# Labels of the path's blocks: a predicated copy within each row's line in place of a minimum and a maximum

## The chip, the cores and the metric

The program runs on one core of a Trainium2 chip. The metric is the device time in microseconds (us) of one execution. Five engines work side by side, each through its own list of instructions, and meet at semaphores: TensorE (PE: matmuls), VectorE (DVE), ScalarE (ACT), GpSimd (POOL) and SyncE (SP, which here only starts transfers).

## The reference, cut to what matters

The inputs are x and a context, each of shape (4, 256, 128), in fp32. First the context's rows are aligned to the rows of the normed x by dynamic time warping: a 256 x 256 table of distances, the costs R by a recurrence over it, and the cheapest path traced back from the last corner. At a tie the path prefers the diagonal, then up, then left.

```python
aligned = expand(ctx, layernorm(x))      # for each batch, as follows
D = pairwise_euclidean(small, large)
R[i, j] = D[i, j] + min(R[i-1, j], R[i, j-1], R[i-1, j-1])
(i, j) from (255, 255) back:  argmin of R[i-1, j-1], R[i-1, j], R[i, j-1]
expanded[j] += small[i]                  # along the path
x = x + tanh(g_xattn) * aligned
x = x + tanh(g_ffn) * moe(layernorm(x))
```

The second step, `moe`, is a mixture of 8 experts (128 to 336 to 128, silu gate) with a softmax router; for each token a small actor network says how many of the best experts count.

## The kernel before, in words

Everything is written out by hand, engine by engine, with explicit semaphores; no scheduler changes the order.

The path is looked for from both ends, so that there are 8 problems (2 directions x 4 batches) of 128 rows x 256 columns. A **sweep** over 142 steps on VectorE computes the costs (`sweep_step`, L877 to L884). For each cell two signs are kept on the way, as +1 or -1 in fp16: plane 0 says whether the step is not to the left, plane 1 whether up is better than the diagonal. They go through DRAM, so that then each of 128 partitions holds one **block** of 8 rows x 256 columns of one problem (8 problems x 16 blocks), in `masks`.

The **label loop** (L905 to L920 of before) is run by VectorE over the 8 rows of all blocks at once. A label of a column, a number between 0 and 1 that grows with the column, says in which column a path that is in this column now would leave the block at the other side. `lab` holds 257 labels a line (the first is 0). Each row makes a new line from the last: `lab_t` is the minimum of the label from above (`src[1:257]`) and the sign of plane 1; `lab_e` is the maximum of that and the label from the diagonal (`src[0:256]`). For a sign of +1 the label from above is left, for -1 that of the diagonal. A scan along the columns (L918) then takes over the left neighbour's label wherever plane 0 says so. Each instruction waits for the one before (`link`), and from row 1 on also for ScalarE's copy of that row's signs (`copied`; `copy_signs`, L695 to L697). The last scan counts `labels_ready`.

ScalarE makes the sign copies, with a `move_low` (part of the weights' split, L654) behind each, and then four long copies `by_token` (L711, L712) into `upsum` and `turned`. From these GpSimd makes `exit2` in two instructions (L553, an addition, once `labels_ready` stands too; L558, a multiplication).

TensorE has, ahead of its wait for `labels_ready`, the split of the weights (`weight_low`, L1247, L1248) and the matmuls that put x into the sums (L1269). Then come 15 maps (L1275), one for each block border; from these VectorE finds the entry of each block, one after the other (L930). Behind the last map stand 12 warm-up matmuls on zeros (`warm_up`, L1159), and behind them the matmul that hands the entries to the partitions (L1280). Now VectorE follows the path through the 8 rows of each block (L946, L951, L941; it waits for `exit_ready` first), TensorE adds up the context's rows (L1290, L1291), and the second norm and the experts follow (L1307 to L1309, VectorE L1065 and L1079, ScalarE L742 and L748).

Of the kernel before, what the change touches and what calls it, by code (L numbers as in the profile page):

```python
# [22 lines left out]
BATCH, ROWS, DIM = 4, 256, 128  # L23
EXPERTS, INNER, MAX_K, ACTOR = 8, 336, 6, 50
P = 128
# [3 lines left out]
PROBLEMS = DIRS * BATCH  # L29
# [13 lines left out]
BLOCK = 8  # L43
# [31 lines left out]
LABEL = 1.0 / 1024  # L75
# [26 lines left out]
def slot_of(lane):  # L102

    return lane % NEIGHBOURS * APART + lane // NEIGHBOURS
# [93 lines left out]
H_BLOCK, H_LABEL, H_TWICE, H_TWICE2, H_TWICE4, H_EXIT = 0, 128, 384, 640, 896, 1152  # L198
# [2 lines left out]

def build(nc, x_tok, ctx_t, ctx_blk, gates, w_gu, w_down, w_heads, b_a1, w_choice,
          const32, const16, const_meet, dist_dram, sign_dram, score_dram, out):
    F32, F16, F32R, U32 = mybir.dt.float32, mybir.dt.float16, mybir.dt.float32r, mybir.dt.uint32
    ALU, ACT, AX = mybir.AluOpType, mybir.ActivationFunctionType, mybir.AxisListType

    with ExitStack() as stack:
        def sb(name, shape, dtype=F32):
            return stack.enter_context(nc.sbuf_tensor(name, shape, dtype))

        def sem(name):
            return stack.enter_context(nc.semaphore(name))
# [3 lines left out]
        c16 = sb("c16", [P, H_WIDTH], F16)  # L216
# [30 lines left out]
            return alignment.enter_context(nc.sbuf_tensor(name, shape, dtype))  # L247

        masks = sb("masks", [P, LANES, BLOCK, LANE_COLS, 2], F16)
        lab = sb("lab", [P, 2, ROWS + 1], F16)  # L250
        ctxb = sb("ctxb", [P, BLOCK, DIM])
        ctx_part = sb("ctx_part", [P, BLOCK, DIM], F32R)
        ctx_hi = sb("ctx_hi", [P, BLOCK, BATCH, DIM], F32R)
# [27 lines left out]
        upsum = sb("upsum", [P, BLOCK, ROWS], F16)  # L281
        lab_t = sb("lab_t", [P, ROWS], F16)
        lab_e = sb("lab_e", [P, ROWS], F16)
# [7 lines left out]
        signs = sb("signs", [P, BLOCK, 2, ROWS], F16)  # L291
# [52 lines left out]
        copied = sem("copied")  # L344
# [5 lines left out]
        up_label_ready, upsum_ready = sem("up_label_ready"), sem("upsum_ready")  # L350
        labels_ready, map_psum, entries_ready = map(sem, ("labels_ready", "map_psum", "entries_ready"))
# [26 lines left out]
        def map_at(i):  # L378

            return bank[i // 2 % MAP_BANKS][0:PROBLEMS, (i % 2) * ROWS:(i % 2 + 1) * ROWS]  # L380
# [215 lines left out]
        def _(sc):  # L596
# [97 lines left out]

            def copy_signs(r, planes):  # L695
                nc.scalar.activation(signs[:, r, planes].rearrange("p m (l j) -> p m l j", l=LANES),
                                     masks[:, :, r, :, planes].rearrange("p l j m -> p m l j"), ACT.Copy).then_inc(copied, 1)  # L697

            sc.wait_ge(masks_in, 16 * (BLOCKS - 1))
            sc.wait_ge(last_in, 16 * (LANES - LAST_ROWS + 1))  # L700
            copy_signs(0, slice(0, 1))
            for r in range(1, BLOCK):
                copy_signs(r, slice(0, 2))
                i = SWEEP_LOWS + GAP_LOWS + r - 1
                if i < len(PIECES):
                    move_low(i)
            copy_signs(0, slice(1, 2))
            sc.wait_ge(met, 1)
            sc.wait_ge(copied, BLOCK + 1)
            def by_token(dst, plane, scale, done):  # L710
                nc.scalar.activation(dst[0:P // 2], signs[0:P // 2, :, plane, :], ACT.Copy, scale=scale).then_inc(done, 1)  # L711
                nc.scalar.activation(dst[P // 2:P], signs[P // 2:P, :, plane, ::-1], ACT.Copy, scale=scale).then_inc(done, 1)  # L712

            by_token(upsum, 1, 0.5 * LABEL, up_label_ready)
            by_token(turned, 0, 1.0, turned_in)
            for i in range(SWEEP_LOWS + GAP_LOWS + BLOCK - 1, len(PIECES)):
                move_low(i)
# [68 lines left out]
        def _(dve):  # L786
            steps = [0]

            def link(ins):

                steps[0] += 1
                ins.then_inc(dve_step, 1)
                dve.wait_ge(dve_step, steps[0])
# [110 lines left out]
            dve.wait_ge(masks_in, 16 * (BLOCKS - 1))  # L904
            dve.wait_ge(last_in, 16 * (LANES - LAST_ROWS + 1))  # L905
            for r in range(BLOCK):
                src, dst = lab[:, r % 2], lab[:, (r + 1) % 2]
                if r:
                    dve.wait_ge(copied, r + 1)
                    link(nc.vector.tensor_tensor(out=lab_t[:], in0=src[:, 1:ROWS + 1], in1=signs[:, r, 1, :], op=ALU.min))  # L910
                else:
                    link(nc.vector.tensor_tensor(out=lab_t[:].rearrange("p (l j) -> p l j", l=LANES),
                                                 in0=src[:, 1:ROWS + 1].rearrange("p (l j) -> p l j", l=LANES),
                                                 in1=masks[:, :, 0, :, 1], op=ALU.min))
                link(nc.vector.tensor_tensor(out=lab_e[:], in0=lab_t[:], in1=src[:, 0:ROWS], op=ALU.max))
                if not r:
                    dve.wait_ge(copied, 1)
                scan = nc.vector.tensor_tensor_scan(out=dst[:, 1:ROWS + 1], data0=signs[:, r, 0, :], data1=lab_e[:],  # L918
                                                    initial=0.0, op0=ALU.max, op1=ALU.min)
                if r < BLOCK - 1:  # L920
                    link(scan)
                else:
                    scan.then_inc(labels_ready, 1)

            for k in range(BLOCKS - 1, 0, -1):
                i = BLOCKS - 1 - k
                dve.wait_ge(map_psum, min(i // 2 * 2 + 2, BLOCKS - 1))
                if k < BLOCKS - 1:
# [7 lines left out]
                                                in1=c32[:, C_DIAG:C_DIAG + BLOCKS], op0=ALU.mult, op1=ALU.mult,  # L936
# [216 lines left out]
        def _(pe):  # L1153
            mm = nc.tensor.matmul
# [116 lines left out]
            for k in range(BLOCKS - 1, 0, -1):  # L1271
                i = BLOCKS - 1 - k
                if i % 2 == 0 and i >= 2 * MAP_BANKS:
                    pe.wait_ge(entries_ready, i - 2 * MAP_BANKS + 2)
                mm(map_at(i), c16[:, H_BLOCK + k * PROBLEMS:H_BLOCK + (k + 1) * PROBLEMS], lab[:, 0, 1:ROWS + 1], start=True, stop=True).then_inc(map_psum, 1)  # L1275
            pe.wait_ge(entries_ready, BLOCKS - 9)
            warm_up(12, 7)
            pe.wait_ge(entries_ready, BLOCKS - 1)
# [139 lines left out]
def constants():  # L1418

    import numpy as np  # L1420

    c32 = np.zeros((P, C_WIDTH), np.float32)
    p = np.arange(P)
    c32[p, C_IDENT + p] = 1
    problem, block = p // BLOCKS, p % BLOCKS
    c32[p, C_DIAG + block] = 1
    c32[problem, C_BATCH + p] = 1
    c32[:, C_TIE], c32[:, C_TIE + 1] = TIE, -TIE
    slots = [slot_of(lane) for lane in range(LANES)]
    slots += [s for s in range(SLOT) if s not in slots]  # L1430
    for first in range(0, P, SLOT):
        c32[first + np.array(slots), C_ORDERLY + first + np.arange(SLOT)] = 1
    e = np.arange(EXPERTS)
    c32[:, C_EARLIER:C_EARLIER + 64] = -TIE * (e[None, :] < e[:, None]).reshape(-1)
    c32[p, C_TURN + P - 1 - p] = 1
    for lane in range(LANES):
        for x in range(12):
            g = x % PROBLEMS
            c32[g * SLOT + slot_of(lane), C_LANE + 12 * lane + x] = 1
    c32[:, C_ORDER:C_ORDER + MAX_K] = MAX_K - np.arange(MAX_K)  # L1440
    c32[p, C_MINE + problem % BATCH] = 1
    c32[p, C_PICK + p % EXPERTS] = 1
    c32[:, C_FIRST] = np.where(p % SLOT == 0, 0.0, FAR)
    c16 = np.zeros((P, H_WIDTH), np.float16)
    c16[p, H_BLOCK + block * PROBLEMS + problem] = 1
    j = np.arange(ROWS)
    for at, v in ((H_LABEL, 2 * j + 1), (H_TWICE, 2 * j), (H_TWICE2, 2 * j + 2), (H_TWICE4, 2 * j + 4),
                  (H_EXIT, 2 * j + 2.5)):
        c16[:, at:at + ROWS] = v * LABEL
        if at != H_LABEL:  # L1450
            c16[P // 2:, at:at + ROWS] = v[::-1] * LABEL
    meet = np.zeros((PROBLEMS, 2, ROWS), np.float32)
    for g in range(PROBLEMS):
        upright = 2 * ROWS - j if g < BATCH else ROWS + 1 + j
        slanted = 1 + j if g < BATCH else ROWS - 1 - j
        label = ((2 * j + 1) * LABEL).astype(np.float32).view(np.uint32) >> 15
        meet[g] = ((1 << 30) + (np.stack([upright, slanted]) << 17) + label).astype(np.uint32).view(np.float32)
    return c32, c16, meet.reshape(PROBLEMS, 2 * ROWS)
# [55 lines left out]
```

## Time and profile before

| | |
|---|---|
| time, median of 3 runs | 240.72 us (240.38 to 241.31) |
| the profiled execution | 242.89 us, span 240.9 us from first to last instruction |
| mean granted TensorE clock | 0.934 of full speed |
| busy share of the span | PE 82%, DVE 82%, ACT 52%, POOL 15% |

The profile is of one execution, and its own time is a little above those of the runs. A busy share is a mean over stages with different limits; which instruction ends last at a place is told by the chain of waits. In the rows, `L918` is line 918 of the kernel, a form such as `128x256 f16` is partitions x elements, and names of tiles stand as out<-in.

### The profile page before, as it was taken

What the parts mean: (1) busy time and instruction counts of PE and PEld (TensorE: products, weight loads), DVE (VectorE), ACT (ScalarE), POOL (GpSimd) and SP (SyncE); (2) the same over time, 40 slices, a digit from 0 to 9 for tenths busy, and PEclk for the clock granted to TensorE, in tenths of its full rate; (3) what the DMA queues carried; (4) which work ended last, traced back from release to release, by engine and by line L of the source; (5) the groups of instructions that cost most, each with busy time, mean ns of one, the idle gap of its engine ahead of it and who ended that gap; (6) DMA issues with size and microseconds to landing.
All of it is one profiled execution on the core that took longest, in us unless ns stands there. A gap on an engine that the chain in (4) does not pass through costs nothing.

```text
span 240.9 us, 3347 instructions
## 1 busy us (share of the span) xinstructions
PE 198.5 (82%) x867; PEld 138.2 (57%) x867; DVE 197.8 (82%) x882; ACT 124.7 (52%) x217; POOL 35.5 (15%) x28
## 2 busy tenths in 40 slices
PE   6950573948677889963989999999998999999994
PEld 2640452626354558531355667876785778878873
DVE  5761998999999996897597896979699998999982
ACT  3540065466946553899000496865354564555640
POOL 8000000000000000007500010004443220222430
PEclk9995589986999999999599997999999999999999
DMA  6059699211221212000000000033468041411101
GB/s 232 2 112 200 184 439 314 76 44 33 65 67 33 69 33 78 9 3 1 0 0 0 0 3 0 1 86 94 132 169 227 18 113 47 132 44 44 67 22 44
DMA packets 14165, 19.49 MB, mean 81 GB/s; under 512 B 1787, under 2 KB 9531, under 8 KB 13891
## 3 DMA queue, kind: packets, MB, share of 16 engines
q1 hardware_dynamic: 13154, 18.35, 25.2%
q10 hardware_dynamic: 992, 0.93, 1.2%
q8 instruction: 7, 0.11, 0.2%
q14 instruction: 12, 0.09, 0.1%
HBM read 15.38 MB, written 3.87 MB: 80 GB/s over the span
## 4 chain that ended last, share of the span: by engine, by line
DVE 41%; PE 41%; issue 6%; ACT 5%; DMA 4%; SPq 1%; POOLq 1%; DVEq 0%; ACTq 0%
DVE ring L884 11%; PE bank L1307 9%; PE bank L1309 8%; PE bank L1308 8%; DVE mring L879 8%; DVE mring L877 7%; PE bank L1159 3%; DVE act L1065 3%; DVE lab L918 2%; DMA Dk<-dist_dram 2%; DVE act_lo L1079 2%; PE bank L1290 2%; DVE junk L930 2%; ACT act_hi L748 2%; PE bank L1291 2%
## 5 line engine op out<-in xcount | busy, mean ns | idle before, releaser
L1212 PE MATMUL bank<-ring,c 128*128 128x256 f32 (+2 forms) x80 | 26.7, 418 | 23.8 <-DVE ring L884 23.8
L742 ACT ACTIVATE silu<-bank 128x512 f32<-128x512 f32 x42 | 25.0, 598 | 32.4 <-PE bank L1309 32.3
L1065 DVE TENSOR_TENSOR act<-silu,bank 128x512 f32<-128x512 f32 x42 | 28.7, 685 | 10.6 <-ACT silu L742 8.3
L884 DVE TENSOR_TENSOR_SCAN ring<-mring,Dk 128x33 f32<-128x33 f32 x142 | 32.2, 227 | 6.1 <-DMA Dk<-dist_dram 6.0
L641 ACT ACTIVATE K<-bank,c 128x256 f16<-128x256 f32 (+2 forms) x40 | 17.6, 509 | 36.7 <-PE bank L1213 36.7
L1307 PE MATMUL bank<-xT_hi,gu_hi 128*128 128x512 f32 x82 | 34.3, 418 | 1.0 <-DVE act L1070 0.8
L1212 PEld LDWEIGHTS bank<-ring,c 128*128 128x128 f32 x80 | 14.6, 208 | 34.1 <-DVE ring L884 32.8
L1079 DVE TENSOR_TENSOR act_lo<-act,act_hi 128x512 fp32r<-128x512 f32 x42 | 33.1, 790 | 0.2 <-issue 0.2
L1308 PE MATMUL bank<-xT_lo,gu_hi 128*128 128x512 f32 x82 | 32.8, 400 | 0.0
L1309 PE MATMUL bank<-xT_hi,gu_lo 128*128 128x512 f32 x82 | 32.7, 399 | 0.0
L877 DVE TENSOR_TENSOR mring<-ring 128x32 f32<-128x32 f32 x142 | 27.4, 193 | 5.9
L748 ACT ACTIVATE act_hi<-act 128x512 fp32r<-128x512 f32 x42 | 26.2, 627 | 6.1 <-DVE act L1070 4.5
L574 POOL TENSOR_TENSOR acc<-acc,scaled 128x512 f32<-128x512 f32 x12 | 15.8, 1316 | 47.1 <-DVE scaled L1089 47.1
L879 DVE STREAM_SHUFFLE mring<-ring 128x1 f32<-128x1 f32 x142 | 21.5, 152 | 0.3 <-issue 0.3
L553 POOL TENSOR_TENSOR upsum<-upsum,c 128x2048 f16<-128x2048 f16 x1 | 4.1, 4052 | 104.3 <-ACT upsum L712 104.3
L1307 PEld LDWEIGHTS bank<-xT_hi,gu_hi 128*128 128x128 f32 x82 | 15.6, 190 | 6.4 <-DVE act L1070 2.5
L1308 PEld LDWEIGHTS bank<-xT_lo,gu_hi 128*128 128x128 f32 x82 | 15.7, 192 | 3.9 <-issue 0.5
L1309 PEld LDWEIGHTS bank<-xT_hi,gu_lo 128*128 128x128 f32 x82 | 15.7, 191 | 3.8
L1307 PE MATMUL bank<-act_hi,dn_hi 128*128 128x512 f32 x42 | 17.2, 409 | 0.6 <-DVE act_lo L1079 0.2
L1309 PE MATMUL bank<-act_hi,dn_lo 128*128 128x512 f32 x42 | 16.9, 401 | 0.0
L1308 PE MATMUL bank<-act_lo,dn_hi 128*128 128x512 f32 x42 | 16.8, 399 | 0.0
L1159 PE MATMUL bank<-warm_in,warm_w 128*128 128x512 f16 x49 | 15.4, 476 | 1.5 <-POOL warm_w L545 1.5
(188 smaller groups left out, 349.6 us busy)
## 6 DMA issues: line engine op xcount, KB each, us to landing
score_wide<-score_dram SPq DMA_DIRECT2D x16, 256.0 KB, 3.4
gu_w<-w_gu SPq DMA_DIRECT2D x1, 2688.0 KB, 11.5
sign_dram<-K SPq DMA_DIRECT2D x16, 128.0 KB, 1.7
dn_w<-w_down SPq DMA_DIRECT2D x1, 1344.0 KB, 15.9
score_mix<-score_dram SPq DMA_DIRECT2D x8, 160.0 KB, 3.4
Dk<-dist_dram SPq DMA_DIRECT2D x4, 260.0 KB, 4.6
masks<-sign_dram SPq DMA_DIRECT2D x15, 64.0 KB
dist_dram<-DT SPq DMA_DIRECT2D x6, 132.0 KB, 2.9
```

Of the source, the lines that this page charges most:

```text
L742: nc.scalar.activation(silu[:, v % 2, :], bank[v % 2][:], ACT.Silu).then_inc(silu_ready, 1)
L748: nc.scalar.activation(act_hi[:, v % ACT_RING, :], act[:, v % 2, :], ACT.Copy).then_inc(act_hi_ready, 1)
L877: nc.vector.tensor_tensor(out=mring[:, u, 1:LANE_COLS + 1], in0=ring[:, before, 0:LANE_COLS], in1=ring[:, before, 1:LANE_COLS + 1], op=ALU ...
L879: nc.vector.stream_shuffle(out=mring[:, (u + 1) % RING, 0:1], in_=ring[:, before, LANE_COLS:LANE_COLS + 1], mask=mask).then_inc(sweep, 1)
L884: nc.vector.tensor_tensor_scan(out=ring[:, u, :], data0=mring[:, u, :], data1=Dk[:, :, t], initial=FAR, op0=ALU.min, op1=ALU.add)\
L1065: product = nc.vector.tensor_tensor(out=act[:, v % 2, :], in0=silu[:, v % 2, :], in1=bank[2 + v % 2][:], op=ALU.mult)
L1079: nc.vector.tensor_tensor(**low_operands(v)).then_inc(act_lo_ready, 1)
L1159: last = mm(bank[at][:], warm_w[:], warm_in[:], start=True, stop=True)
L1212: mm(dst, orderly, left, start=True, stop=False)
L1307: mm(dst, w_hi, a_hi, start=start, stop=False)
L1308: mm(dst, w_hi, a_lo, start=False, stop=False)
L1309: return mm(dst, w_lo, a_hi, start=False, stop=stop)
```

## The change

In rows 1 to 7 of the label loop, the minimum and the maximum go. In their place one predicated copy writes `src[1:257]` over `src[0:256]`, in the same line, wherever the sign of plane 1 is not zero; the scan reads the changed line. For that, ScalarE copies the signs through Relu, so that they are 1 or 0 in place of 1 or -1, and the predicate is their 16 bits read as an integer. Row 0 keeps its minimum and maximum, which read the signs from `masks` as they came. Since a line is now changed after it has been read, `lab` has a line for each row (nine) in place of two, and TensorE reads the last. With signs of 1 and 0, the scale of `upsum` and one table of constants change.

```diff
-        lab = sb("lab", [P, 2, ROWS + 1], F16)
+        lab = sb("lab", [P, BLOCK + 1, ROWS + 1], F16)
...
-                                     masks[:, :, r, :, planes].rearrange("p l j m -> p m l j"), ACT.Copy).then_inc(copied, 1)
+                                     masks[:, :, r, :, planes].rearrange("p l j m -> p m l j"), ACT.Relu).then_inc(copied, 1)
...
-            by_token(upsum, 1, 0.5 * LABEL, up_label_ready)
+            by_token(upsum, 1, LABEL, up_label_ready)
...
             for r in range(BLOCK):
-                src, dst = lab[:, r % 2], lab[:, (r + 1) % 2]
+                src, dst = lab[:, r], lab[:, r + 1]
                 if r:
                     dve.wait_ge(copied, r + 1)
-                    link(nc.vector.tensor_tensor(out=lab_t[:], in0=src[:, 1:ROWS + 1], in1=signs[:, r, 1, :], op=ALU.min))
+                    link(nc.vector.copy_predicated(src[:, 0:ROWS], signs[:, r, 1, :].bitcast(U16), src[:, 1:ROWS + 1]))
                 else:
                     link(nc.vector.tensor_tensor(out=lab_t[:].rearrange("p (l j) -> p l j", l=LANES),
                                                  in0=src[:, 1:ROWS + 1].rearrange("p (l j) -> p l j", l=LANES),
                                                  in1=masks[:, :, 0, :, 1], op=ALU.min))
-                link(nc.vector.tensor_tensor(out=lab_e[:], in0=lab_t[:], in1=src[:, 0:ROWS], op=ALU.max))
-                if not r:
+                    link(nc.vector.tensor_tensor(out=lab_e[:], in0=lab_t[:], in1=src[:, 0:ROWS], op=ALU.max))
                     dve.wait_ge(copied, 1)
-                scan = nc.vector.tensor_tensor_scan(out=dst[:, 1:ROWS + 1], data0=signs[:, r, 0, :], data1=lab_e[:],
+                scan = nc.vector.tensor_tensor_scan(out=dst[:, 1:ROWS + 1], data0=signs[:, r, 0, :], data1=src[:, 0:ROWS] if r else lab_e[:],
                                                     initial=0.0, op0=ALU.max, op1=ALU.min)
...
-                mm(map_at(i), c16[:, H_BLOCK + k * PROBLEMS:H_BLOCK + (k + 1) * PROBLEMS], lab[:, 0, 1:ROWS + 1], start=True, stop=True).then_inc(map_psum, 1)
+                mm(map_at(i), c16[:, H_BLOCK + k * PROBLEMS:H_BLOCK + (k + 1) * PROBLEMS], lab[:, BLOCK, 1:ROWS + 1], start=True, stop=True).then_inc(map_psum, 1)
...
-                  (H_EXIT, 2 * j + 2.5)):
+                  (H_EXIT, 2 * j + 2)):
```

In the kernel before, VectorE's list reads so where the label loop begins, row 0 and row 1 (the scan is named by its class, and `waits` names the semaphores):

```order
L901 TENSOR_SCALAR entry<-top_place 8x1 [waits dve_step]
L912 TENSOR_TENSOR lab_t<-lab,masks 128x256 [waits last_in,masks_in,met]
L915 TENSOR_TENSOR lab_e<-lab_t,lab 128x256 [waits dve_step]
L918 SCALAR_TENSOR_TENSOR lab<-signs,lab_e 128x256 [waits copied,dve_step]
L910 TENSOR_TENSOR lab_t<-lab,signs 128x256 [waits copied,dve_step]
L915 TENSOR_TENSOR lab_e<-lab_t,lab 128x256 [waits dve_step]
L918 SCALAR_TENSOR_TENSOR lab<-signs,lab_e 128x256 [waits dve_step]
```

In the changed kernel the same place of VectorE's list reads so (the scan is line 917 now):

```order
L901 TENSOR_SCALAR entry<-top_place 8x1 [waits dve_step]
L912 TENSOR_TENSOR lab_t<-lab,masks 128x256 [waits last_in,masks_in,met]
L915 TENSOR_TENSOR lab_e<-lab_t,lab 128x256 [waits dve_step]
L917 SCALAR_TENSOR_TENSOR lab<-signs,lab_e 128x256 [waits copied,dve_step]
L910 COPY_PREDICATED lab<-signs,lab 128x256 [waits copied,dve_step]
L917 SCALAR_TENSOR_TENSOR lab<-signs,lab 128x256 [waits dve_step]
```

Row 0 is the same; from row 1 on, one instruction stands where two stood, seven times, with the same wait for `copied` ahead of it. The lists of the other engines hold the same instructions in the same order.

## Rows read from the trace of the kernel before

**Rows 1.** The page's chain that ended last: shares by engine, by line.

```profile
DVE 41%; PE 41%; issue 6%; ACT 5%; DMA 4%; SPq 1%; POOLq 1%; DVEq 0%; ACTq 0%
```

**Rows 2.** The chain in order of time: start, us, what.

```profile
98.06 0.44 DVE lab_t L912
...
99.57 0.30 DVE lab_t L910
99.90 0.30 DVE lab_e L915
100.23 0.71 DVE lab L918
100.95 0.30 DVE lab_t L910
...
108.51 0.71 DVE lab L918
109.26 0.40 PE bank L1275 x2
109.68 0.49 DVE junk L930 x2
...
114.64 0.37 PE bank L1275
115.02 5.23 PE bank L1159 x12
120.25 0.43 PE bank L1280 x2
...
120.92 0.30 DVE within L946
...
130.95 3.04 PE bank L1159 x14
```

**Rows 3.** Groups by line and form, VectorE, 94 to 123 us: busy, mean ns, idle before.

```profile
L918 DVE TENSOR_TENSOR_SCAN lab<-signs,lab_e 128x256 f16<-128x256 f16 x8 | 5.5, 694 | 0.3
L915 DVE TENSOR_TENSOR lab_e<-lab_t,lab 128x256 f16<-128x256 f16 x8 | 2.3, 293 | 0.3
L910 DVE TENSOR_TENSOR lab_t<-lab,signs 128x256 f16<-128x256 f16 x7 | 2.0, 292 | 0.2
L930 DVE DVE_READ_ACCUMULATOR junk<-c,entry,bank 8x1 f32 x15 | 1.1, 70 | 0.0
...
L951 DVE CUSTOM_DVE_ANT_0 junk<-within,exit 128x256 f32<-128x256 f16 x2 | 0.8, 422 | 0.0
...
L912 DVE TENSOR_TENSOR lab_t<-lab,masks 128x256 f16<-128x256 f16 x1 | 0.4, 427 | 0.2 <-DMA masks<-K 0.2
```

**Rows 4.** ScalarE: groups of sign copies and square roots by form, then its timeline.

```profile
L696 ACT ACTIVATE signs<-masks 128x512 f16<-128x512 f16 x7 | 4.4, 629 | 0.0
...
L631 ACT ACTIVATE DT<-DT 128x512 f32<-128x512 f32 x4 | 2.5, 632 | 2.7 <-DVE DT L856 2.7
...
99.58 0.63 ACT L696 ACTIVATE signs<-masks 128x512 f16<-128x512 f16 x1
...
104.50 0.63 ACT L696 ACTIVATE signs<-masks 128x512 f16<-128x512 f16 x1
...
107.84 1.91 ACT L712 ACTIVATE upsum<-signs 64x2048 f16<-64x2048 f16 x1
...
113.63 1.28 ACT L722 ACT_TABLE_LOAD   x1
```

**Rows 5.** Timeline of TensorE, GpSimd and VectorE: start, us, instruction, idle before.

```profile
105.65 1.95 PE L1269 MATMUL bank<-x,c 128*128 128x512 f32 x4 [1.10 <-ACT dn_lo L654]
...
109.26 0.49 PE L1275 MATMUL bank<-lab,c 128*8 128x256 f16 x3 [1.65 <-DVE lab L918]
...
109.82 4.05 POOL L553 TENSOR_TENSOR upsum<-upsum,c 128x2048 f16<-128x2048 f16 x1 [104.31 <-ACT upsum L712]
113.95 4.05 POOL L558 TENSOR_TENSOR exit<-upsum,turned 128x2048 f16<-128x2048 f16 x1
...
118.58 0.07 DVE L930 DVE_READ_ACCUMULATOR junk<-c,entry,bank 8x1 f32 x1
```

**Rows 6.** Stretches: us, busy of PE, PEld, DVE, ACT, POOL; PEclk, DMA share, GB/s.

```profile
112.00:113.00 1.00, 0.35 (x2) 0.05 (x2) 0.52 (x3) 1.00 (x1) 1.00 (x1) 1.00 0.00 0
114.00:115.00 1.00, 0.37 (x3) 0.14 (x3) 0.79 (x5) 0.91 (x1) 1.00 (x1) 0.50 0.00 0
...
121.00:122.00 1.00, 0.64 (x3) 0.10 (x1) 0.93 (x5) 0.00 (x0) 0.00 (x0) 1.00 0.00 0
148.00:149.00 1.00, 1.00 (x4) 0.81 (x3) 0.93 (x5) 0.00 (x0) 0.00 (x0) 0.50 0.00 0
```

More of the change, by code:

```diff
@@ L203, in build @@
           const32, const16, const_meet, dist_dram, sign_dram, score_dram, out):
-    F32, F16, F32R, U32 = mybir.dt.float32, mybir.dt.float16, mybir.dt.float32r, mybir.dt.uint32
+    F32, F16, F32R, U32, U16 = mybir.dt.float32, mybir.dt.float16, mybir.dt.float32r, mybir.dt.uint32, mybir.dt.uint16
     ALU, ACT, AX = mybir.AluOpType, mybir.ActivationFunctionType, mybir.AxisListType
```

## The prediction, made before the changed kernel was run

> **What bounds the kernel now.** The shares of the whole span say little here: by the chain of waits VectorE and TensorE hold 41% each [rows 1], since the program is a row of stages with different limits. So I read the chain in order of time around the changed lines [rows 2]. From 98.06 to 109.2 us every piece of it is VectorE in the label loop: a minimum (0.30 us), a maximum (0.30), a scan (0.71), again and again, with nothing of another engine between. A row of this loop starts every 1.38 us (99.57, 100.95). At 109.26 TensorE takes the labels to the maps (L1275), VectorE walks through 15 entries (L930), and at 115.02 TensorE goes through 12 warm-up matmuls that end at 120.25; only then come the entry matmul (L1280) and, at 120.92, the first `within` (L946). So between labels and path the stage ends on the warm-ups, and these are queued behind the last map matmul at 114.64, which waits for entries. The whole piece hangs on the labels' end, one thing behind the other, and moves with it until something else comes late.
>
> Three things could come late, and I looked each up. ScalarE makes the sign copies that each row waits for [rows 4]; TensorE has the matmuls that load the sums queued ahead of the maps [rows 5]; GpSimd makes `exit2`, which L946 waits for [rows 5].
>
> **The change part by part.** In each of rows 1 to 7 two VectorE instructions (L910, 0.292 us, and L915, 0.293) become one predicated copy; the scan (0.694) stays, now reading the line itself [rows 3]. Row 0 keeps its three instructions. By the starts in the chain [rows 2], the minimum and what follows it until the maximum take 0.33 us, the maximum to the scan 0.33, the scan to the next row 0.72: 1.38 together. With a predicated copy of duration c and the same 0.035 us to the next instruction, a row takes c + 0.035 + 0.72.
>
> The trace of before has no predicated copy, so c is bounded by VectorE's rows on 256 elements per partition of 128 partitions [rows 3]. Lowest: the minimum that it replaces, with the same two fp16 sources, 0.292. Middle: instructions at about one element per cycle longer, L912 with strided masks, 0.427, and L951, two fp16 sources, 0.422. Highest single instruction: the scan, 0.694. The three bounds give per row 1.05, 1.18 and 1.45 us, and over seven rows 2.3 and 1.4 us gained, or 0.5 lost. I take 0.42: the instruction also has to leave elements unwritten, and writes its own source shifted by one element, which no row at 0.29 does.
>
> Whether the low bound is open may hang on alignment. A line of `lab` is 257 fp16 values, so the next line starts 514 bytes on, and L910 reads it from its second value: in one of two rows that read isn't on a four-byte boundary. The chain shows both kinds at 0.30 us (99.57 and 100.95, [rows 2]), so a start two bytes off cost the minimum nothing. The Trainium skill ("VectorE: DVE Perf Modes", section on mode 2×_1P) asks for 16-bit values, step one and four-byte alignment for two elements per cycle; by that rule the predicated copy, whose source and destination lie two bytes apart, would never get it, and the sum would go by 0.42 (1.4 us gained); by the rows alone it could go by 0.29 (2.3 us, before the cap below). No row here shows which holds for this instruction.
>
> What I cost at nothing:
> - Relu in place of Copy in the nine sign copies: on 128x512 operands from SBUF the copies take 0.629 us and the square roots 0.632 [rows 4], so another function changes nothing. The order of ScalarE's instructions is the same with no further table load; one would cost 1.28 us [rows 4].
> - The wait for the sign copies. Row 2's copy ends at 100.21 (99.58 + 0.63) and its label step would start at 100.75 (99.57 + 1.18); row 7's ends at 105.13 (104.50 + 0.63) and its step would start at 106.65 [rows 4]. Even at c = 0.29 rows 2 and 7 would start at 100.62 and 105.87. ScalarE doesn't become the bound.
> - The new constants and scales (LABEL for 0.5 LABEL, 2j + 2 for 2j + 2.5) change values, not shapes. The first memset writes nine columns in place of two, while VectorE waits for the lane ends.
>
> Now what follows the labels, with c = 0.42. They end 7 x 0.20 = 1.40 us earlier, so the maps can start at 109.26 - 1.40 = 107.86. The matmuls for the sums end at 105.65 + 1.95 = 107.60 [rows 5]; 0.26 us are left. The entries, the last map matmul and the warm-ups then shift by 1.40 (the warm-ups to 113.62 and their end to 118.85), and L946 to 119.52. `exit2` doesn't move: GpSimd's first instruction starts at 109.82, released by ScalarE's `upsum` (107.84 + 1.91 = 109.75), which hangs on ScalarE's own copies and not on the labels; two times 4.05 us end at 118.00 [rows 5]. That is 1.5 us before L946 wants it, so nothing is given back there. Behind L946 the path, the sums, the second norm and the experts run in one line with data that is long there, and shift as a whole.
>
> Sum: 242.89 (the profiled execution, span 240.9 and 2.0 around it) - 1.40 = 241.49. The median of the runs, 240.72, lies 2.17 below the profiled one, and I take the same 1.40 off it: **239.3 us**, 0.6% less. What a measurement of this kernel tells from no change is some 0.5%, or 1.2 us; the forecast stands just beyond it.
>
> **The rivals.**
> 1. The copy is as quick as the minimum (0.29). The labels are ready at 109.26 - 2.31 = 106.95, but TensorE is still at the sums until 107.60, so the maps start there and the gain is 1.66: 239.1 us. For it: the same operands as L910. Against it: the unwritten elements, and the overlap of what it reads with what it writes. Chance 0.17.
> 2. The copy costs what the scan costs (0.694). A row takes 1.45 in place of 1.38: 7 x 0.07 = 0.5 us lost, 241.2, no change that can be told. For it: the scan is the only VectorE row here that handles 256 fp16 values at two cycles' worth each, and the copy too may have to bring in three things (predicate, source, what stays). Against: nothing in it hangs on the element before. Chance 0.14.
> 3. Slower: the copy goes through the data twice, 2 x 0.42 = 0.84 us. A row takes 0.84 + 0.035 + 0.72 = 1.60, and seven rows lose 1.5: 242.3 us. It decides against the change from c = 0.63 on (0.33 + 0.33 - 0.035), and passes 0.5% at c = 0.80. For it: VectorE's rows show instructions that come as two records (L930 and its accumulator read, [rows 3]). Against: these second records are short (0.07). Chance 0.07.
> 4. The clock. The granted clock fell from 1.00 to 0.50 (the lower level, 1.2 GHz) between 112 and 115 us, after TensorE had been busy 0.35 of a microsecond or so in each, and came back by 121 [rows 6]. So the 12 warm-ups took 5.23 us, 0.44 each, where 14 later ones took 3.04, 0.217 each [rows 2]. They therefore ended 1.6 us behind the last entry (118.58 + 0.07, [rows 5]). If TensorE's idle stretches, 1.40 us shorter, leave the clock up, 12 warm-ups take 2.6 and are done by 116.2; then the entries end at 118.65 - 1.40 = 117.25 [rows 5], L946 could start at 118.0, where `exit2` is just ready: 120.92 - 118.05 = 2.87 us gained, 237.9 us. For it: the wait of 1.65 us ahead of the maps goes down to 0.26 [rows 5]. Against: the thin stretch between 110.3 and 115.0, with map matmuls one by one, stays as it is and only comes sooner. The Trainium skill ("TensorE: Matmul & The Clock Gate", Part 1) says that the gate follows how busy TensorE was lately and that the point of a change differs from run to run; the two levels here agree, and no second profile of before shows how far the fall moves. On the other side, a stretch at 0.50 stands at 148 us [rows 6], among the experts' matmuls, and could become longer or go away. Chance that this decides the time: 0.12, mostly to the faster side.
>
> **How the numbers follow.** My forecast, a copy near 0.42 with the clock as before, has 0.50; the rivals 0.17, 0.14, 0.07 and 0.12. The forecast gains more than 1.2 us in somewhat over two thirds of its cases, as it lies only 0.2 beyond (0.34); rival 1 in most (0.15); the clock in half to two thirds (0.07): faster 0.55 in all, rounded. Rival 3 and an unlucky clock give slower 0.08, the rest is 0.37. The range reaches from rival 4's side, of which its end is left out, to beyond rival 2: 238.2 to 241.4. Outside are rival 3 and about two thirds of rival 4, some 0.15.
>
> **What would show it.** In the changed profile the group L910 must be a predicated copy of 7 with a mean of 0.42 (0.29 or 0.69 for rivals 1 and 2), with rows 1.18 us apart; sign copies at 0.63 with no table load ahead of them; the label scan's end near 107.8 and the first map matmul 0.26 after the sums; GpSimd's two instructions still at 109.8 and 113.95; 12 warm-ups at 0.44 each, ending near 118.9 (at 0.22: rival 4); and everything from L946 on 1.40 earlier. The prediction is wrong if the copy costs 0.6 or more, if row waits on ScalarE appear in the label loop, or if the granted clock has other low stretches among the warm-ups or the experts than before.

## The result, and the profile after

The changed kernel takes 239.74 us (median of 20 runs, 238.15 to 240.93), the kernel before 240.91 in 20 runs beside it (239.91 to 242.5). The ratio is 0.9937, with a 95% interval of 0.9917 to 0.9957: 0.63% less, that is 1.5 us, between 1.0 and 2.0. The medians alone lie 1.17 us apart. A run more than 1.5% above the fastest of its kernel is left out of a ratio; this is one run, of experiment 2. The forecast was 239.3 and 1.40 us less than before. The profiled execution spans 238.1 us, 2.8 less than that of before; this is more than the runs show, and the rows say where it comes from.

VectorE's groups in the label loop answer to [rows 3] (busy us, mean ns, idle before):

```profile
L917 DVE TENSOR_TENSOR_SCAN lab<-signs,lab 128x256 f16<-128x256 f16 x7 | 4.9, 694 | 0.2
L910 DVE COPY_PREDICATED lab<-signs,lab 128x256 f16<-128x256 uint16 x7 | 3.0, 430 | 0.2
```

The predicated copy takes 0.430 us, near the 0.42 of the sum. VectorE's timeline of the same loop:

```profile
96.89 0.43 DVE L912 TENSOR_TENSOR lab_t<-lab,masks 128x256 f16<-128x256 f16 x1 [0.25 <-DMA masks<-K]
...
98.41 0.43 DVE L910 COPY_PREDICATED lab<-signs,lab 128x256 f16<-128x256 uint16 x1
98.87 0.69 DVE L917 TENSOR_TENSOR_SCAN lab<-signs,lab 128x256 f16<-128x256 f16 x1
99.60 0.43 DVE L910 COPY_PREDICATED lab<-signs,lab 128x256 f16<-128x256 uint16 x1
...
103.18 0.43 DVE L910 COPY_PREDICATED lab<-signs,lab 128x256 f16<-128x256 uint16 x1
...
105.56 0.43 DVE L910 COPY_PREDICATED lab<-signs,lab 128x256 f16<-128x256 uint16 x1
106.02 0.70 DVE L917 TENSOR_TENSOR_SCAN lab<-signs,lab 128x256 f16<-128x256 f16 x1
```

A row is now 1.19 us (98.41 to 99.60; six rows from 98.41 to 105.56 make 1.19 each), where it was 1.38 [rows 2]. From row 1 on no instruction has an idle time in brackets behind it: the loop waits for nobody. TensorE, GpSimd and the stretches of the clock answer to [rows 5] and [rows 6]:

```profile
104.48 1.96 PE L1268 MATMUL bank<-x,c 128*128 128x512 f32 x4 [1.11 <-ACT dn_lo L654]
106.78 1.04 PE L1274 MATMUL bank<-lab,c 128*8 128x256 f16 x8 [0.34 <-DVE lab L917]
...
110.64 0.44 PE L1274 MATMUL bank<-lab,c 128*8 128x256 f16 x2 [0.78 <-DVE junk L929]
...
112.11 5.30 PE L1158 MATMUL bank<-warm_in,warm_w 128*128 128x512 f16 x12
```
```profile
108.65 4.05 POOL L553 TENSOR_TENSOR upsum<-upsum,c 128x2048 f16<-128x2048 f16 x1 [103.10 <-ACT upsum L712]
112.78 4.05 POOL L558 TENSOR_TENSOR exit<-upsum,turned 128x2048 f16<-128x2048 f16 x1
```
```profile
108.00:110.00 2.00, 0.77 (x4) 0.18 (x4) 1.69 (x8) 1.98 (x2) 1.35 (x1) 1.00 0.00 0
112.00:114.00 2.00, 2.00 (x6) 0.73 (x6) 1.69 (x8) 1.72 (x2) 1.92 (x2) 0.50 0.01 4
...
146.00:147.00 1.00, 1.00 (x4) 0.81 (x3) 0.90 (x5) 0.41 (x1) 0.00 (x0) 0.50 0.00 0
```

TensorE waits 0.34 us for the labels where it waited 1.65; the maps start 0.34 behind the sums. GpSimd is released by ScalarE as before. The granted clock has fallen to 0.50 by the warm-ups, and 12 of them take 5.3 us. The chain in order of time ends this stage as before:

```profile
111.80 0.38 PE bank L1274
112.18 5.23 PE bank L1158 x12
117.41 0.48 PE bank L1279 x2
...
118.13 0.30 DVE within L945
```

Now the 2.8 us. The first label instruction starts at 96.89 against 98.06: 1.17 us lie ahead of everything that was changed. From there to the first map it is 9.89 us against 11.20: 1.31 us, the change. From the first map to the first `within`, 11.35 against 11.66: 0.31 more, which comes back below. From the second norm's first statistics to the end both take 110.4. The first 1.17 us are the distances' way through DRAM: VectorE's wait for them ahead of the sweep's first scan is 5.0 us in place of 6.0, and 0.1 differs ahead of that. Experiment 7 shows that this moves from run to run.

One thing in the chain misleads. It goes back from the label loop to ScalarE's sign copies from 103.18 on:

```profile
102.65 0.53 ACT signs L696
103.18 0.44 DVE lab L910
103.62 0.02 issue
103.64 0.70 DVE lab L917
```

ScalarE's timeline has the copies of rows 5 and 6:

```profile
101.45 0.62 ACT L696 ACTIVATE signs<-masks 128x512 f16<-128x512 f16 x1
...
102.54 0.62 ACT L696 ACTIVATE signs<-masks 128x512 f16<-128x512 f16 x1
```

The copy that ends where the chain turns is that of row 6, while the label instruction at 103.18 is row 5's, which waits for the copy of row 5 (101.45 + 0.62 = 102.07). The semaphore counts all copies, and the chain took the count that came last. VectorE's own timeline, without a gap, decides: there was no wait.

### The profile page after: what moved, and what is told of

Read it like the earlier page. It is cut to its first block, busy times and chain, and to the rows that moved or that the text cites. A ratio compares the mean times of both kernels' runs of the same rounds, so it can differ in the third digit from the quotient of the medians.

```text
span 238.1 us, 3340 instructions
## 1 busy us (share of the span) xinstructions
PE 197.4 (83%) x867; PEld 137.6 (58%) x867; DVE 196.9 (83%) x875; ACT 125.1 (53%) x217; POOL 35.6 (15%) x28
## 4 chain that ended last, share of the span: by engine, by line
PE 42%; DVE 39%; ACT 8%; issue 5%; DMA 3%; POOLq 1%; SPq 1%; DVEq 0%; ACTq 0%
DVE ring L884 11%; PE bank L1306 9%; PE bank L1307 8%; PE bank L1308 8%; DVE mring L879 8%; DVE mring L877 7%; PE bank L1158 3%; DVE act L1064 3%; DVE act_lo L1078 2%; PE bank L1289 2%; DMA Dk<-dist_dram 2%; DVE junk L929 2%; ACT act_hi L748 2%; PE bank L1290 2%; PE bank L1168 2%
## 5 line engine op out<-in xcount | busy, mean ns | idle before, releaser
L1211 PE MATMUL bank<-ring,c 128*128 128x256 f32 (+2 forms) x80 | 25.4, 401 | 24.2 <-DVE ring L884 24.2
L1211 PEld LDWEIGHTS bank<-ring,c 128*128 128x128 f32 x80 | 13.9, 197 | 33.5 <-DVE ring L884 32.3
```

The source lines that it names most:

```text
L1211: mm(dst, orderly, left, start=True, stop=False)
```

## The experiments

All are changes to the changed kernel; each ratio is to the kernel before, run on the same chip (35 runs of it in experiments 1 to 4, 19 in 5 to 7). My theory: the label loop is a straight sum on VectorE, and what follows moves with its end. The rivals: part of the gain is something else in the change; or something else ends the stage from here on.

**Experiment 1: the old pair on the new signs.** A minimum and a maximum work on signs of 1 and 0 too, since labels lie between these.

```diff
-                    link(nc.vector.copy_predicated(src[:, 0:ROWS], signs[:, r, 1, :].bitcast(U16), src[:, 1:ROWS + 1]))
+                    link(nc.vector.tensor_tensor(out=lab_t[:], in0=src[:, 1:ROWS + 1], in1=signs[:, r, 1, :], op=ALU.min))
+                    link(nc.vector.tensor_tensor(out=lab_e[:], in0=lab_t[:], in1=src[:, 0:ROWS], op=ALU.max))
...
-                scan = nc.vector.tensor_tensor_scan(out=dst[:, 1:ROWS + 1], data0=signs[:, r, 0, :], data1=src[:, 0:ROWS] if r else lab_e[:],
+                scan = nc.vector.tensor_tensor_scan(out=dst[:, 1:ROWS + 1], data0=signs[:, r, 0, :], data1=lab_e[:],
```

> The changed kernel with the old minimum and maximum put back in rows 1 to 7, on the signs of 1 and 0; Relu, the constants and the nine lines of labels stay. If the whole gain is the pair on VectorE (my theory), the row's pitch goes back to 1.38 us, the first map comes 11.2 us after the label loop's start, and the time is that of the kernel before, 240.9 (ratio 1.000, within 0.3%). If some of the gain came from Relu, the constants or the lines (rival), the time stays below, down to 239.7 (ratio 0.994).

Measured: ratio 1.0026 (0.9995 to 1.0056). The gain is gone. Its chain in order of time:

```profile
98.35 0.44 DVE lab_t L913
...
99.86 0.30 DVE lab_t L910
100.19 0.30 DVE lab_e L911
100.52 0.70 DVE lab L918
101.24 0.30 DVE lab_t L910
...
109.55 0.40 PE bank L1275 x2
```

The row is 1.38 us again, and from the first label instruction to the first map it is 11.20, as in the kernel before to the hundredth. So Relu, the constants and the nine lines are worth nothing either way that these runs can tell, and the pair is the gain.

Its warm-ups show something else. From the first map on, this kernel has the instructions of the kernel before, and yet its 12 warm-ups took 4.45 us in place of 5.30:

```profile
115.23 4.45 PE L1159 MATMUL bank<-warm_in,warm_w 128*128 128x512 f16 x12
```

The granted clock fell at 112 us and was back at 1.00 by 119; in the kernel before it fell at 113 to 114 and was back by 121 ([rows 6]). The first `within` came 10.71 us after the first map here and 11.66 there. So where the clock falls and rises moves this stage by 0.95 us between two profiles, with no change in it.

**Experiment 2: one more predicated copy per row.** It writes a scratch tile; source, destination and predicate start on the same columns.

```diff
+                    n = ROWS if r < 5 else ROWS // 2
+                    link(nc.vector.copy_predicated(lab_t[:, 0:n], signs[:, r, 1, 0:n].bitcast(U16), lab_e[:, 0:n]))
```

> The changed kernel with one more predicated copy per row into a tile that nobody reads (scratch): in rows 1 to 4 over 256 columns with predicate, source and destination all on four-byte boundaries, in rows 5 to 7 over 128 columns. Duration: if two values a cycle are open to this instruction when aligned, the 256 columns take 0.29 us and the 128 some 0.23; if it handles one value a cycle whatever the alignment, 0.43 and 0.30. Time: if the label loop ends the stage one for one, 4 x 0.465 + 3 x 0.33 = 2.85 us above the changed kernel (some 242.6; with aligned copies at 0.29, some 241.9). If something else ends the stage from here on (GpSimd's exit2 or the sums, rival), less: at the exit2 bound nothing is lost until 1.3 us.

Measured: 242.39 us, ratio 1.0052 (1.0018 to 1.0086), 2.8 us above the changed kernel's 0.9937. TensorE's mean granted clock was 0.913 in its profile (0.948 in the changed kernel's), so only VectorE's rows are read, by group and form, and the start of the first map:

```profile
L910 DVE COPY_PREDICATED lab<-signs,lab 128x256 f16<-128x256 uint16 x7 | 3.0, 430 | 0.2
L912 DVE COPY_PREDICATED lab_t<-signs,lab_e 128x256 f16<-128x256 uint16 x4 | 1.7, 428 | 0.1
L912 DVE COPY_PREDICATED lab_t<-signs,lab_e 128x128 f16<-128x128 uint16 x3 | 0.9, 295 | 0.1
...
98.61 0.43 DVE L914 TENSOR_TENSOR lab_t<-lab,masks 128x256 f16<-128x256 f16 x1 [0.25 <-DMA masks<-K]
...
111.32 2.13 PE L1276 MATMUL bank<-lab,c 128*8 128x256 f16 x10 [3.17 <-DVE lab L919]
```

Aligned or shifted by one element, 256 columns take 0.43 us; 128 columns fewer take 0.133 less, 1.04 ns per column. So neither the shift nor the copying in place costs it anything. From the first label instruction (98.61) to the first map (111.32) it is 12.71 us, 2.8 more than in the changed kernel, and the time follows by as much, give or take 1 us by the two intervals: one for one, as far as that tells, also in this direction.

**Experiment 3: warm-ups in the gaps between the maps.**

```diff
+                if i % 2 and i >= 2 * MAP_BANKS - 1:
+                    warm_up(2, 7)
...
-            warm_up(12, 7)
+            warm_up(4, 7)
```

> The changed kernel with 8 of the 12 warm-up matmuls moved into the waits between the later maps (two behind each pair), 4 left at the end; the number is the same. If the cold warm-ups (0.44 us each at a granted clock of 0.50) are what ends this stage, and a TensorE with less idle time keeps its clock, the granted clock stays at 1.00 from 107 to 118 us, the warm-ups end before the last entry, and the first within starts where exit2 is ready: 1.2 us earlier, 238.5. If the clock falls all the same, 4 warm-ups at 0.44 still end 0.5 us ahead of the last entry and the gain is the same 1.2 in this stage, but the path's matmuls behind it may run at 0.50 and give it back. If entries and not warm-ups end the stage (rival), no change: 239.7.

Measured: 240.71 us, ratio 0.9985 (0.9952 to 1.0019): no better than the kernel before, and above the changed one's 0.9937, though the intervals touch. The expectation of 238.5 was wrong; of its second branch the end came, a path at the low clock. TensorE's timeline and the stretches:

```profile
113.16 1.04 PE L1158 MATMUL bank<-warm_in,warm_w 128*128 128x512 f16 x4
117.02 0.60 PE L1281 MATMUL bank<-entry,c 8*128 8x16 f32 x2 [2.82 <-DVE junk L929]
...
120.28 0.63 PE L1292 MATMUL bank<-ctx_lo,path 128*128 128x512 f32 x1
```
```profile
112.00:114.00 2.00, 1.76 (x9) 0.50 (x7) 1.69 (x8) 1.98 (x2) 1.92 (x2) 1.00 0.02 4
114.00:116.00 2.00, 0.20 (x1) 0.00 (x0) 1.58 (x9) 0.91 (x1) 2.00 (x1) 1.00 0.00 0
116.00:118.00 2.00, 0.98 (x4) 0.67 (x5) 1.04 (x6) 0.00 (x0) 2.00 (x1) 0.60 0.00 0
118.00:120.00 2.00, 1.72 (x5) 0.56 (x4) 1.79 (x8) 0.00 (x0) 0.00 (x0) 0.50 0.00 0
```

The clock stayed at 1.00 through the maps, but then TensorE stood idle for 2.82 us at the entries, the clock fell, and the path's first matmuls ran at 0.50. VectorE's first `within` did come earlier, 10.17 us after the first map in place of 11.35, and there it met the next bound:

```profile
118.10 0.29 DVE L945 TENSOR_SCALAR within<-c,entry 128x256 f16<-128x256 f16 x1 [0.26 <-POOL exit L558]
```

From there to the second norm's first statistics it took 10.47 us in place of 9.59, which gives back 0.9 of the 1.2. By these stages the kernel would be no slower than the changed one; what put most of its runs above isn't in this one profile (240.27 us, one of the lower of 12 runs), and stays open.

**Experiment 4: 6 warm-ups in place of 12.**

```diff
-            warm_up(12, 7)
+            warm_up(6, 7)
```

> The changed kernel with 6 warm-up matmuls in place of 12 behind the maps. If the warm-ups end the stage, they are done some 2.6 us earlier and the first within starts 1.2 us earlier, where exit2 is ready: 238.5, provided that the clock is back for the path. If 12 are needed to bring the clock back, the path's matmuls run at 0.50, each row of the path takes 1.7 us on TensorE in place of 1.06, and the time rises by up to 5 us, 244.

Measured: 240.14 us, ratio 0.9945 (0.9918 to 0.9972): as the changed kernel. The first `within` came 10.18 us after the first map, 1.2 earlier, and waited for `exit2` (L558) again; then the path's matmuls, 0.23 us apart in the changed kernel, were 0.43 apart in the first two rows. In its chain:

```profile
114.24 4.06 POOL exit L558
118.40 0.30 DVE within L945
...
120.02 0.73 PE bank L1289
120.75 0.43 PE bank L1290
121.18 0.43 PE bank L1289
```

From the first `within` (118.40) to the second norm's first statistics (128.82) it is 10.42 us, in the changed kernel 9.59 (118.13 to 127.72): of the 1.2 us, 0.8 were given back. Neither the 238.5 nor the 244 that were expected came: the path began at the low clock, and the clock was back at 1.00 by 124 us.

**Experiment 5: warm-ups paced by the entries.** The gaps of experiment 3, and further:

```diff
-            pe.wait_ge(entries_ready, BLOCKS - 9)
-            warm_up(12, 7)
+            for n in range(BLOCKS // 2, BLOCKS - 1):
+                pe.wait_ge(entries_ready, n)
+                warm_up(2, 7)
...
-            warm_up(4, 7)
+            warm_up(8, 7)
```

> The changed kernel with its warm-ups paced by the entries: two behind each later pair of maps, two more at each of the last seven entries, and 8 in place of 4 behind the entry matmul, so that TensorE never idles long from the first map to the path (30 warm-ups in place of 16). If the clock falls because of the idle time around the entries and exit2, it stays at 1.00 until the path is done, the first within starts where exit2 is ready (some 1.2 us earlier than in the changed kernel) and the path keeps its pace: ratio to before some 0.989, 238.5. If the fall doesn't depend on this (rival), 14 warm-ups at 0.44 in seven waits of 0.58 run late by 2 us and the ratio is 0.994 or above.

Measured: 239.28 us, ratio 0.9885 (0.9844 to 0.9926, from 6 runs). Its stretches:

```profile
107.00:113.00 6.00, 4.92 (x25) 1.42 (x23) 4.65 (x19) 5.93 (x4) 3.27 (x1) 1.00 0.00 0
113.00:119.00 6.00, 6.00 (x25) 1.84 (x24) 4.37 (x20) 1.80 (x2) 4.85 (x2) 1.00 0.00 1
119.00:128.00 9.00, 8.54 (x34) 5.57 (x34) 7.87 (x31) 0.00 (x0) 0.00 (x0) 1.00 0.00 0
```

The granted clock is 1.00 from the maps to the path's end; the first `within` stands 10.15 us behind the first map, where `exit2` is ready, and the path takes 9.59 us as in the changed kernel: nothing is given back. By its median this version beats both kernels; against the changed kernel on the same chip (experiment 7, 0.9925) the intervals overlap (the medians are 0.75 us apart), and what shows the difference is the stage, 10.15 us against 11.13. As experiment 1 has this stage at 10.71 by a luckier clock, how much of it every run gains isn't shown. The three places of the warm-ups were changed together, and the runs don't tell them apart.

**Experiment 6: 9 warm-ups in place of 12** (the one number of experiment 4).

> The changed kernel with 9 warm-up matmuls in place of 12 behind the maps. At the low clock they end 1.3 us earlier, about where the last entry ends (some 116.1 against 117.4 in the changed kernel's own profile), and exit2 is ready 0.7 us later; the first within starts up to 1.2 us earlier. Whether the time follows (ratio 0.989) or the path's first rows run at the low clock and give it back (0.993 to 0.996, as with 6 warm-ups) is the question; I expect the latter, since with 6 the stage gained and the time didn't.

Measured: 239.73 us, ratio 0.9916 (0.988 to 0.9953), between the two cases and compatible with both. In its profile the first `within` came 10.15 us after the first map, at 117.40, and the path took 9.60 us: here nothing was given back, against the expectation. One profile doesn't say how often that is so.

**Experiment 7: the changed kernel again**, beside experiments 5 and 6.

> The changed kernel as it is, as a reference beside the two others: ratio 0.994 as at first (0.992 to 0.996), the label loop of 9.9 us from its first instruction to the first map, and a copy of 0.43 us. If the label loop's start moves between 96.9 and 98.6 again, that part of the span's difference in the first pair of profiles (1.17 us) is the transfers' chance and not the change.

Measured: 240.03 us, ratio 0.9925 (0.9895 to 0.9955), as at first. Its timeline has:

```profile
97.79 0.43 DVE L912 TENSOR_TENSOR lab_t<-lab,masks 128x256 f16<-128x256 f16 x1 [0.24 <-DMA masks<-K]
...
107.67 1.04 PE L1274 MATMUL bank<-lab,c 128*8 128x256 f16 x8 [0.32 <-DVE lab L917]
```

The label loop starts at 97.79, and the first map comes 9.88 us later. Over all nine profiles the loop's start lies between 96.89 and 98.61, and the sweep's first scan, which waits for the distances, between 21.62 and 23.33, with kernels that are the same up to there but for one memset of 0.07 us. So the 1.17 us of the first pair are the transfers' chance.

## Why the prediction was right

- **The copy's price.** It was bounded by 0.29 and 0.69 and taken at 0.42; it is 0.430. The row of 1.18 us is 1.19, and the gain up to the first map 1.31 us (1.32 in experiment 7) against 1.40. Rivals 1 to 3 (0.29, 0.69, 0.84) fall with this row. The reason given for 0.42 holds only in part: the shift between source and destination has no share in it, since experiment 2's aligned copies take 0.428. By that the alignment rule of the Trainium skill ("VectorE: DVE Perf Modes", mode 2×_1P) can't be what kept the copy from 0.29. The same page of the Trainium skill, in its section on the perf-mode tier table, has another rule, that an operation is capped at the fastest mode that a program was written for; the 0.428 us of an aligned copy agree with that, and no run here shows the programs themselves. So what keeps the copy from 0.29 stays open.
- **Relu, constants, lines at nothing.** Experiment 1 shows it: 11.20 us to the first map as before. The sign copies take 0.629 us as in [rows 4], and ScalarE's next table load is the one that stood there before.
- **No wait for the sign copies.** VectorE's timeline has no gap.
- **The sums ahead of the maps.** The maps were forecast 0.26 us behind them and came 0.34 behind.
- **One for one to the end.** Shown by doses on both sides: 1.31 us less in the loop and 1.0 to 2.0 less in the time; 2.8 more in the loop (experiment 2) and 2.8 more in the time, to within 1 us.
- **`exit2` has 1.5 us to spare.** GpSimd ended at 112.78 + 4.05 = 116.83, and the first `within` started at 118.13: 1.3. GpSimd's first instruction started 11.76 us after the label loop's start in both kernels (109.82 - 98.06, 108.65 - 96.89), so it didn't move with the labels. Experiments 3 and 4 used that up and then waited for it, so it is the next bound, where the prediction had it.
- **The clock (rival 4).** In the first pair it fell ahead of the warm-ups with the shorter wait too, 0.44 us each. That the wait ahead of the maps would matter is therefore not borne out; experiment 5 shows which idle time does matter: that among the maps, at the entries and behind them, taken together. Rival 4's time, 2.87 us less, needs this clock, and experiment 5, which has it, comes to 2.8 by its ratio (0.9885 of 240.91; 1.8 to 3.8 by its interval) and to 2.1 by the medians (239.28, and 241.37 for the kernel before).

Not foreseen was a term of 0.36 us behind the first map. In the kernel before, VectorE stood still for 0.46 us ahead of the sixth entry, and the next pair of maps came later by 0.36 (a wait of 1.14 in place of 0.78 in the changed kernel's timeline above). VectorE's and TensorE's timelines of the kernel before:

```profile
112.95 0.47 DVE L930 SCALAR_TENSOR_TENSOR junk<-c,entry,bank 8x256 f32<-8x256 f16 x1 [0.46 <-DVE junk L930]
...
113.48 0.53 PE L1275 MATMUL bank<-lab,c 128*8 128x256 f16 x2 [1.14 <-DVE junk L930]
```

So the warm-ups started 5.69 us after the first map there (114.95 - 109.26) and 5.33 in the changed kernel (112.11 - 106.78); 0.31 of that was left at the first `within`. The same entry was held for 0.46 us in the profiles of experiments 1 and 2 and in none of the other six. By their pages these three kernels ran 882 VectorE instructions, the six 875. So this time too goes with the seven instructions that the change takes out; by what way stays open. The 1.40 us of the forecast were therefore 1.31 in the loop, sized nearly right, without these 0.36. The runs (1.0 to 2.0 us) don't tell 1.31 from 1.67, and that they came to 1.5, so near to 1.40, is in part luck.

## What to carry to other kernels

A select between two neighbours, done as a minimum and a maximum, is one predicated copy in place, if the predicate can come as zero or not from a copy that is made anyway. What it is worth is the two durations less one (0.33 + 0.33 - 0.47 us a row here), and nothing of it is lost only where the loop is alone on the path: look for the engine's timeline without gaps, and then for the next thing that comes late (here `exit2`, 1.3 us away). Padding matmuls behind a serial stage are part of the path once the clock is low (0.44 us each here): try pacing them by the stage's own semaphore, as in experiment 5, where they neither ended the stage nor let the clock fall.

## What the runs showed of the hardware

- A predicated copy of fp16 values with a 16-bit predicate takes 0.430 us for 256 columns (0.428 with everything on four-byte boundaries) and 0.295 for 128, 1.04 ns per column, where a minimum of two fp16 tensors of 256 takes 0.292.
- TensorE's granted clock fell to 0.50 among the first experts (144 to 153 us) in four of the nine profiles (before, changed, changed again and experiment 2) and not in the others. From the second norm's first statistics to the end, those four take 110.38, 110.38, 110.43 and 110.42 us, the other five (experiments 1 and 3 to 6) 109.65 to 109.73: such a fall costs 0.7 us there, and the kernels are the same in that part. A single pair of profiles can so differ by 0.7 us for no reason of the change, and by 0.95 at the warm-ups (experiment 1).
